# Attention as the scale of the relu, and source one-hots of two chunks in one operation, in the first layer of a graph network

### What does this kernel compute?

```python
def _L0_gnn_ref(x, edge_index, ...):
    src, dst = (edge_index[0], edge_index[1])
    ...
    for _ in range(STEPS):                       # 2
        edge_feat = jnp.concatenate([h[src], h[dst]], axis=-1)
        messages = _mlp2(edge_feat, msg_W1, msg_b1, msg_W2, msg_b2)
        att = jax.nn.sigmoid(_mlp2(edge_feat, att_W1, att_b1, att_W2, att_b2))
        weighted = messages * att
        aggregated = jax.ops.segment_sum(weighted, dst, num_segments=num_nodes)
        ...
```

### What was edited?

ACT no longer takes a plain relu of each pair. It waits for the step's sigmoid and then takes the relu of each chunk by itself, with that chunk's attention as the per-partition scale (attention is positive, so the result is att * relu). DVE's source one-hots are no longer multiplied by attention: one operation compares the iota with the local indices of two chunks, and waits only for PE's use of the buffer. PE waits for the one-hots of the pair and for the chunk's scaled relu, and its second product takes attention in place of the column of ones. POOL waits, for each chunk, until the scaled relu of the chunk in that slot is done.

```diff
--- before.py
+++ after.py
@@ -1125,8 +1125,7 @@
                 for j in range(RING):
                     pool.wait_ge(indexed[j], i * 16 + 16)
                     for q in range(U):
-                        if q % 2 == 0:
-                            pool.wait_ge(cut, i * RING * PR + (j * PR + q // 2 + 1))
+                        pool.wait_ge(cut, i * CH + (j * U + q + 1))
                         pool.wait_ge(dotted, i * CH + (j * U + q + 1))
                         pool.sem_inc(admitted, 1)
                         nc.gpsimd.indirect_dma_start(there[:, j, q, :], None, table,
@@ -1155,18 +1154,17 @@
                     nc.vector.scalar_tensor_tensor(prod[:, j % 2, q, :], there[:, j, q, F:2 * F], 0.0, w["att_w2"][:, :],
                                                    ALU.max, ALU.mult, accum_out=dot[:, j % 2, q:q + 1]).then_inc(dotted, 1)
 
-            def weigh(i, j, m):
+            def spot(i, j, m):
                 if m == 0:
-                    dve.wait_ge(gated, i * RING + (j + 3))
                     dve.wait_ge(added, i * CH + (j * U + U))
-                for q in (2 * m, 2 * m + 1):
-                    nc.vector.tensor_scalar(hot_s[:, j % 2, q, :], k["iota"][:, :], g["loc"][:, ds(i * CH + (j * U + q), 1)],
-                                            att[:, j % 2, q:q + 1], ALU.is_equal, ALU.mult).then_inc(weighted, 1)
+                nc.vector.tensor_tensor(hot_s[:, j % 2, 2 * m:2 * m + 2, :], k["iota"][:, None, :].to_broadcast([P, 2, P]),
+                                        g["loc"][:, ds(i * CH + (j * U + 2 * m), 2)].rearrange("p (q o) -> p q o", o=1).to_broadcast([P, 2, P]),
+                                        ALU.is_equal).then_inc(weighted, 1)
 
             def combine(i, j, before, after):
                 for m in range(PR):
                     if before is not None:
-                        weigh(*before, m)
+                        spot(*before, m)
                     for q in (2 * m, 2 * m + 1):
                         dve.wait_ge(gathered[j][q], i * 16 + 16)
                     dve.wait_ge(spread, i * (RING * PR) + (2 * PR + j * PR + m + 1))
@@ -1190,20 +1188,20 @@
             for j in range(RING):
                 combine(LOOPS - 1, j, step(LOOPS - 1, j, -1), (LOOPS - 1, j + 1) if j + 1 < RING else None)
             for m in range(PR):
-                weigh(LOOPS - 1, RING - 1, m)
+                spot(LOOPS - 1, RING - 1, m)
 
         @block.scalar
         def _(act):
-            act.sem_inc(cut, RING * PR)
+            act.sem_inc(cut, CH)
             act.sem_inc(gated, 2)
             with act.Fori(0, LOOPS) as i:
                 for j in range(RING):
                     act.wait_ge(added, i * CH + (j * U + U))
-                    for m in range(PR):
-                        act.wait_ge(summed, i * (RING * PR) + (j * PR + m + 1))
-                        nc.scalar.activation(relu[:, j % 2, 2 * m:2 * m + 2, :], there[:, j, 2 * m:2 * m + 2, 0:F], ACT.Relu).then_inc(cut, 1)
                     act.wait_ge(dotted, i * CH + (CH + j * U + U))
                     nc.scalar.activation(att[:, j % 2, :], dot[:, j % 2, :], ACT.Sigmoid, bias=w["att_b2"][:, 0:1]).then_inc(gated, 1)
+                    act.wait_ge(gated, i * RING + (j + 3))
+                    for q in range(U):
+                        nc.scalar.activation(relu[:, j % 2, q, :], there[:, j, q, 0:F], ACT.Relu, scale=att[:, j % 2, q:q + 1]).then_inc(cut, 1)
 
         @block.tensor
         def _(pe):
@@ -1227,10 +1225,11 @@
 
             def add_pair(i, j, m, blocks):
                 for q in (2 * m, 2 * m + 1):
-                    pe.wait_ge(weighted, i * CH + (j * U + q + 1))
+                    pe.wait_ge(weighted, i * RING * PR + (j * PR + m + 1))
+                    pe.wait_ge(cut, i * CH + (CH + j * U + q + 1))
                     nc.tensor.matmul(wide(ps)[:, ds(blocks[q] * F, F)], hot_s[:, j % 2, q, :], relu[:, j % 2, q, :],
                                      start=False, stop=True, skip_group_check=True)
-                    nc.tensor.matmul(wide(ps)[:, ds(blocks[q] + NP, 1)], hot_s[:, j % 2, q, :], k["ones"][:, 0:1],
+                    nc.tensor.matmul(wide(ps)[:, ds(blocks[q] + NP, 1)], hot_s[:, j % 2, q, :], att[:, j % 2, q:q + 1],
                                      start=False, stop=True, skip_group_check=True).then_inc(added, 1)
 
             def half_step(now, before):
```

### Where does the old version spend its time?

The page is one execution under the profiler, slowest core; times in us unless marked ns, Lnnn a source line. Parts: engine busy times, 40 slices in busy tenths (PEclk is TensorE's granted clock), DMA queues, the critical chain, the costliest instruction groups (busy, mean ns, idle before and its releaser), DMA issues. The chain is left out here.

```text
span 9535.8 us, 140764 instructions
## 1 busy us (share of the span) xinstructions
PE 5956.9 (62%) x31661; PEld 4905.1 (51%) x31662; DVE 4896.5 (51%) x16872; ACT 1142.3 (12%) x3164; POOL 5019.3 (53%) x4831
## 2 busy tenths in 40 slices
PE   3555555666777677767779999656666664332333
PEld 2555554555666566656545555456666663222221
DVE  7555554455555455555555555345544553443445
ACT  0111111111111011111112222100000000000000
POOL 0555664555555255555358888244444442666651
PEclk6555555777777777877889999865655666556665
DMA  3334434333333233333235555333333332333330
GB/s 119 95 95 94 97 97 122 95 90 93 95 96 96 63 97 92 96 94 92 58 64 81 78 81 81 64 85 88 87 87 86 85 74 45 73 70 72 71 63 22
DMA packets 955995, 794.34 MB, mean 83 GB/s; under 512 B 588231, under 2 KB 781315, under 8 KB 954243
## 3 DMA queue, kind: packets, MB, share of 16 engines
q0 software_dynamic: 264032, 434.24, 19.4%
q1 hardware_dynamic: 689996, 352.44, 14.9%
q10 hardware_dynamic: 1888, 6.69, 0.4%
HBM read 701.64 MB, written 89.92 MB: 83 GB/s over the span
## 5 line engine op out<-in xcount | busy, mean ns | idle before, releaser
L1132 POOL DMA_INDIRECT there<-table_wide,idx x1664 | 1593.9, 958 | 1477.6 <-DVE prod L1155 605.7
L1223 PE MATMUL ps<-here,hot_t 128*128 x3328 | 1226.0, 503 | 638.5 <-DVE there L1174 604.5
L2044 POOL DMA_INDIRECT there<-table_wide,idx x832 | 790.4, 950 | 997.2 <-DVE msg L2120 453.5
L1174 DVE TENSOR_TENSOR there<-there,ps 128x512 f32<-128x512 f32 x832 | 570.8, 686 | 1166.8 <-PE ps L1223 421.2
L2411 POOL DMA_INDIRECT there<-table_narrow,idx x832 | 787.7, 947 | 652.9 <-issue 242.3
L1223 PEld LDWEIGHTS ps<-here,hot_t 128*128 128x128 f32 x3328 | 734.5, 244 | 761.0 <-issue 674.7
L1720 POOL DMA_INDIRECT partial_sums<-row_sums1a,idx1a x632 | 1000.9, 1584 | 230.6 <-issue 201.2
L653 POOL DMA_INDIRECT rec<-out_recd,posd x806 | 809.5, 1004 | 568.7 <-issue 253.8
L1231 PE MATMUL ps<-relu,hot_s 128*128 128x128 f32 x3328 | 882.0, 357 | 138.6 <-DVE hot_s L1163 106.3
L2494 PE MATMUL ps<-here,hot_t 128*128 x1664 | 374.4, 398 | 866.0 <-DVE prod L2439 424.6
L1653 PE MATMUL ps<-src_hot1a,edge_parts1a 128*128 128x512 bf16 x4800 | 868.3, 334 | 0.0
(11 more groups left out here) (419 smaller groups left out, 9869.8 us busy)
## 6 DMA issues: line engine op xcount, KB each, us to landing
locrows<-loc_row SPq DMA_DIRECT2D x416, 256.0 KB
krowd<-key_row SPq DMA_DIRECT2D x201, 256.0 KB
src_rows1a<-src_row SPq DMA_DIRECT2D x79, 512.0 KB
there<-table_wide,idx POOLq DMA_INDIRECT x2496
lrowd<-lo_row SPq DMA_DIRECT2D x201, 128.0 KB
attr_raw<-in_edge_attr SPq DMA_DIRECT2D x201, 128.0 KB
there<-table_narrow,idx POOLq DMA_INDIRECT x832
rec<-out_recd,posd POOLq DMA_INDIRECT x806
```

Of the source, the lines that this page charges most:

```text
L1132: nc.gpsimd.indirect_dma_start(there[:, j, q, :], None, table, bass.IndirectOffsetOnAxis(idx[:, j, q:q + 1], 0)).then_inc(gathered[j][q], 16)
L1174: nc.vector.tensor_tensor(pair, pair, ps[:, WORK, :], ALU.add).then_inc(summed, 1)
L1223: last = nc.tensor.matmul(ps[:, WORK, (q % 2) * 2 * F:(q % 2 + 1) * 2 * F], hot_t[:, j % 2, q * P:(q + 1) * P], here[:, :, :].rearrange("p ...
L2044: nc.gpsimd.indirect_dma_start(there[:, j, q, :], None, table, bass.IndirectOffsetOnAxis(idx[:, j, q:q + 1], 0)).then_inc(gathered[j][q], 16)
```

### How long did it take before?

| what | value |
|---|---|
| time, median of 3 runs (lowest to highest) | 9524.52 us (9489.26 to 9550.35) |
| the profiled execution's own time, and its span | 9537.55 us, 9535.8 us |
| busy over the span: PE, DVE, POOL, ACT | 5956.9, 4896.5, 5019.3, 1142.3 us |
| the two passes: first to last sum (L1174), the node update between them included | 1704.2 to 4699.8 us |
| relu of a pair (L1204), 128 x 256 | 417 ns |
| sigmoid of eight columns (L1206) | 301 ns |
| one gather of a chunk on POOL (L1132) | 958 ns |

### What happened to the run time?

The edit cost 2.0% of the run time.

The changed kernel takes 9717.22 us (median of 10 runs, 9698.72 to 9734.49) against 9527.42 us for the kernel before (10 runs, 9489.26 to 9578.83). The ratio is 1.0195, 95% interval 1.0173 to 1.0216, about 190 us: clearly slower, by close to 2%. The profiled execution has a span of 9721.8 us.

The account below looks back on a forecast made before the run. The prediction held that neither VectorE nor TensorE arithmetic alone bounds the 13.9 us step, with about 4.6 us of stalls. A 130 us gain and 330 us loss gave net +200 us: 9720 us, range 9350 to 10150.

Parts of the forecast that it names:

- The data is not late.: First layer's passes: gathers run about three steps ahead, so a later slot release does not make data late.
- About 4.6 us of a step are stalls.: First layer's passes: a step costs 13.9 us, but 9.26 us once POOL has issued its last gather.
- If the sums keep stalling until a burst is over, the next step ends later.: DVE's sums in the first layer: eight gathers form a 10 us burst from the step's end, delaying the next step.
- The size of the loss: Slots freed some 7 us later; a quarter counted, 1.6 us a step, 330 us over 208 steps.
- The size of the gain: Merged one-hots on DVE: a third of 250 us, 80 us, plus half of 109.3 us attention wait; together -130 us.
- The total: Whole kernel: net +200 us, 9720 us; slower by over 1% had chance 0.47, faster by over 1% 0.33.

### Why the range and the direction were right, and which sizes were off

**The main cause.** The scaled relu has to read the gathered rows after the sigmoid, so it frees the ring's slots only at the end of a step. POOL then issues the step's eight indirect gathers as one burst of about 10 us that begins at the step's end (in one step from 4106.74 to 4116.43 us), where the kernel before issued mostly groups of two, four or six, and the third and fourth sum of the next step stall in it (in that step they start at 4113.80, inside the burst, and at 4118.29, after it). Undoing only that, by an early plain relu and a second pass of ACT that scales it, gave 9495.25 us against 9717.22 us for the change. Adding only the late release to the kernel before gave 9984.52 us against 9523.46 us. The idle time before the sums that is named "DMA" or "remote" rose from 616.5 to 829.6 us (424.3 and 405.3); with the late release alone it is 1029.9 us, with the early release put back 582.0 us.

**"The data is not late."** Right. A version of the changed kernel in which each gather also waits for a dot of the following step, and so comes later but in pace with the dots, took 9461.58 us, 0.9934 of the kernel before (0.9912 to 0.9955). And when the kernel before had its sums wait for no gather, its time stayed at 9522.04 us against 9523.46 us.

**"About 4.6 us of a step are stalls."** Right: the prediction read 9.26 us for a step in which POOL gathers nothing, and with the gathers left out altogether a step took 9.26 us and the kernel 970 us less, 4.7 us a step.

**"If the sums keep stalling until a burst is over, the next step ends later."** Right in the main, and this was the step that decided the sign. With the late release alone, a burst from 3005.71 to 3015.41 held a sum until 3015.64; the sigmoid that lets the next burst begin came at 3020.15. In the changed kernel the stall did not last until the end of the burst: the third sum started 2.6 us before it.

**The size of the loss.** It was put at 330 us, a quarter of a 7 us delay per step. (A quarter of 7 us is 1.75 us, or 364 us over 208 steps; the prediction wrote 1.6 us.) In the changed kernel it measures 222 us against the version with the early release (9717.22 - 9495.25), or 1.07 us a step, and 256 us against the paced one. Alone on the old kernel it measures 461 us, 2.2 us a step. The quarter was a guess between bounds, and no row carried it.

**The size of the gain.** It was put at 130 us, from 0.3 us of DVE per pair, a third of it counted, and half of the wait for attention. With the early release put back it measures 28 us between medians (0.9948 to 0.9996 of before, 4 to 50 us), with the paced release 62 us. DVE did lose its work: the one-hots' busy time fell from 512.6 to 340.1 us, and their wait for attention went from 109.3 us to nothing. But the time turned into idle time before the sums: with the early release 639.2 us of waits for PE in place of 421.2. That is where the estimate failed. In this kernel PE fills one PSUM bank, DVE sums it, and only then may PE fill it again; by these idle times, work taken from DVE between two sums is mostly given back as a wait for PE. The merged operation also takes 419 ns, more than the 0.29 us that was read from the target one-hots, an operation over as many columns.

**The total** of 9720 us was met to 3 us because a gain put 70 to 100 us too high met a loss put 75 to 110 us too high. That closeness is luck. The cause is not; the direction followed from it, but was held to be nearly open (a chance of 0.47 for slower by over 1%).

**TensorE's clock is not the cause.** In the two passes the granted clock was 0.78 in the changed kernel and 0.78 in the version with the early release, and PE was busy for 2214.4 and 2178.7 us, 36 us apart, so at most a small part of the 222 us can be slower matmuls. Within a step the clock does fall behind a stall. In a step of the changed kernel it was 1.00 (2.4 GHz) while DVE and PE stood waiting, and 0.50 (1.2 GHz) just after PE began again. Three stretches of the changed kernel (length; busy times of PE, its weight loads, DVE, ACT and POOL; granted clock, DMA share, GB/s):

```profile
4106.00:4108.00 2.00, 1.94 (x13) 1.85 (x14) 0.63 (x2) 1.96 (x7) 0.96 (x2) 1.00 0.00 0
4112.00:4114.00 2.00, 0.23 (x3) 0.14 (x2) 0.20 (x1) 0.00 (x0) 1.63 (x2) 1.00 0.86 205
4114.50:4116.50 2.00, 1.87 (x5) 1.52 (x6) 0.75 (x5) 0.00 (x0) 1.63 (x2) 0.50 0.44 133
```

The same four target matmuls take 2.07 us in the last stretch (from 4114.63), and 1.13 us at the full clock (from 4108.94).

**What stays open.** Why the late release costs 461 us on the old kernel and 222 us in the changed one was not isolated. The waits named "DMA" or "remote" grew by 413.4 us in the one and by 213.1 us in the other, and the granted clock in the passes was 0.74 and 0.78. In the changed kernel the stall is split over two sums of a step. Nor do the runs say which resource an indirect gather holds that DVE's sum or PE's semaphore needs.

### What carries over to other kernels?

When an operation that frees a buffer is moved behind a later result, look at when its refill will then be issued, not only at whether the refill still comes in time: here a ring with several steps of spare data lost 2% because the refills became one burst. When DMAs from POOL run beside a tight exchange between PE and DVE, release them in pace with the work and not all at the end of a step. Work taken from DVE counts only as far as its next operation doesn't wait for PE anyway.

### What did the runs show of the hardware that was not expected?

- 1,664 indirect gathers, 128 rows of 1 KB each, cost the two passes about 970 us, and not by data that is waited for: without them the kernel took 8531.45 us against 9501.56 us, and a step 9.26 us in place of about 13.8, while taking away only the sums' wait for the data changed nothing (9522.04 us). How the 970 us divide between the stall and the slower clock behind it (0.79 granted in the passes with gathers, 0.99 without) was not measured.
- It is the indirect form that costs. Plain copies of the same bytes, started by POOL on the same software queue, took 8519.28 us; the passes ran from 1681.9 to 3711.2 us, 2029 us in place of 2996. These copies read consecutive rows, and POOL took 546 ns for each in place of 960, so the scattered reads, the building of descriptors from an index and the time on POOL were not told apart. The Trainium skill (SBUF — State Buffer, Who interferes with whom) says that DMA traffic does not contend with a compute engine, and the plain copies agree: DVE's sums took 686 ns with and without the traffic.
- The same section of the Trainium skill says that a DVE instruction with at most one SBUF input, outside the two-port modes, does not contend with GpSimd. The sum has one input in SBUF and one in PSUM, and its own length agrees (687 ns before and after). Yet in the kernel before, waits of up to 6.0 us that are named "DMA" or "remote" stand in front of it while POOL issues indirect gathers, and none with plain copies or without gathers. A length that stays the same does not show that nothing is held up; which instruction or signal is late was not isolated.
- The profile named that stall "DMA" or "remote" even in a kernel whose sums wait for no DMA (613.6 us). A releaser is inferred, and a kernel with that wait taken away is what shows whether it is real.
